# The second product of the cross feed-forward from three passes of rounded parts and rests

## The diff under test

From the first turn of stage D on, the second product takes a rounded hidden part and its rest, and the rounded `w12` and its rest: hidden high by weight high, hidden low by weight high, hidden high by weight low. ScalarE copies each quarter of `b_hT` rounded into `a_hT_hi`, VectorE subtracts and writes the rest in place. The rest of `w12` is loaded each turn from DRAM into the place of `a_split` once the keys are transposed. `w12` is prepared at the end of the third turn, as the others are. Since that place overlaps the last experts' weights, the expert loads are cut in groups; the last up weight and three down weights follow the drain turn's `D.out`. The names of tiles and semaphores (`w12_hi`, `w12_low`, `d_hhi`, `d_hlow`) are added with them.

```diff
--- before.py
+++ after.py
@@ -75,16 +75,23 @@
 PLAN = [a_s(0, 1), a_s(2, 3), ("lengths", "C", 0), ("out", "D", 0), ("out", "D", 1), ("rows", "C", 0)]
-PLAN += [b_s(0, 1, 2, 3), ("weigh", "A", 0), ("distances", "C", 0), ("out", "D", 2), ("expert", "C", 0)]
+PLAN += [b_s(0, 1, 2, 3), ("high", "D", 3), ("low", "D", 2), ("weigh", "A", 0), ("distances", "C", 0)]
+PLAN += [("out", "D", 2), ("expert", "C", 0), ("low", "D", 3)]
 PLAN += [a_s(4, 5), a_s(6, 7), ("weigh", "B", 0), a_s(8, 9), a_s(10, 11), ("weigh", "A", 1), ("out", "D", 3)]
 PLAN += [a_s(12, 13), a_s(14, 15), ("weigh", "A", 2), ("out", "D", 4), b_s(4, 5, 6, 7), ("weigh", "A", 3)]
 PLAN += [("out", "D", 5), ("weigh", "B", 1), ("norm", "A", 0), ("norm", "A", 1), ("norm", "B", 0), ("norm", "B", 1)]
-DRAIN_PLAN = [("lengths", "C", 0)] + [("out", "D", n) for n in range(6)]
-
-
-LAST_B_PLAN = [("lengths", "C", 0), ("out", "D", 0), ("rows", "C", 0), b_s(0, 1, 2, 3), ("distances", "C", 0)]
+OUT_PASSES = [(part, t, j) for parts, js in ((("hh", "lh"), range(4)), (("hh", "lh"), range(4, 6)),
+                                             (("hh", "lh"), range(6, 8)), (("hl",), range(8)))
+              for part in parts for t in range(2) for j in js]
+
+
+DRAIN_PLAN = [("lengths", "C", 0), ("low", "D", 2), ("low", "D", 3)] + [("out", "D", n) for n in range(6)]
+
+
+LAST_B_PLAN = [("lengths", "C", 0), ("out", "D", 0), ("rows", "C", 0), b_s(0, 1, 2, 3), ("high", "D", 3)]
+LAST_B_PLAN += [("low", "D", 2), ("low", "D", 3), ("distances", "C", 0)]
 LAST_B_PLAN += [("out", "D", 1), ("out", "D", 2), ("expert", "C", 0), b_s(4, 5, 6, 7), ("weigh", "B", 0)]
 LAST_B_PLAN += [("out", "D", 3), ("norm", "B", 0), ("weigh", "B", 1), ("out", "D", 4), ("out", "D", 5), ("norm", "B", 1)]
@@ -137,7 +144,7 @@
     BANK_OF[_job] = _bank
     BANKS.setdefault(_bank, []).append(_job)
-SPLIT = ("w11", "w01", "w02",)
+SPLIT = ("w11", "w01", "w02", "w12")
 SPLIT_FROM = 3
 PHASES = [(0, 1, "P"), (1, 1, "PA"), (2, 1, "PAB"), (3, 1, "PABD"), (4, B - 4, "PABDC"), (B, 1, "ABDC"),
@@ -539,12 +548,13 @@
     r2 = doubles(pr, in_pa, {
         "w01": ("w01_hi", [P, C, HID]), "w02": ("w02_hi", [P, J, D]), "a_xnT": ("a_zT_hi", [P, C, S]),
         "a_qk": ("w01_low", [P, C, HID]), "a_p": ("w02_low", [P, J, D]), "a_yT": ("a_zT_low", [P, C, S]),
-        "a_hT": ("a_hT_hi", [P, J, S])})
-    w01_hi, w02_hi, a_zT_hi, w01_low, w02_low, a_zT_low, a_hT_hi = (r2[n] for n in (
-        "w01_hi", "w02_hi", "a_zT_hi", "w01_low", "w02_low", "a_zT_low", "a_hT_hi"))
-    weight = {"w01": w01, "w02": w02, "w11": w11}
-    weight_hi = {"w01": w01_hi, "w02": w02_hi, "w11": w11_hi}
-    low_place = {"w01": w01_low, "w02": w02_low, "w11": w11_low}
+        "a_hT": ("a_hT_hi", [P, J, S]), "a_split": ("w12_low", [P, J, D])})
+    w01_hi, w02_hi, a_zT_hi, w01_low, w02_low, a_zT_low, a_hT_hi, w12_low = (r2[n] for n in (
+        "w01_hi", "w02_hi", "a_zT_hi", "w01_low", "w02_low", "a_zT_low", "a_hT_hi", "w12_low"))
+    d_hT_hi = a_hT_hi
+    weight = {"w01": w01, "w02": w02, "w11": w11, "w12": w12}
+    weight_hi = {"w01": w01_hi, "w02": w02_hi, "w11": w11_hi, "w12": w12_hi}
+    low_place = {"w01": w01_low, "w02": w02_low, "w11": w11_low, "w12": w12_low}
     pr.close()
     under_up = ExitStack()
     up_low = sbuf(under_up, "up_low", [P, E, C, 2 * EH], F32R)
@@ -662,16 +672,28 @@
         for dst, src in later_loads:
             sp.dma_start(dst, src).then_inc(s_later, 16)
-        def load_experts():
-
-            after(sp, "b_xl", B - 1)
-            for e in range(E):
+        def load_up(which):
+
+            for e in which:
                 sp.dma_start(up[:, e], w_view(d["L0_ffn_up_w"][e])).then_inc(s_up[e], 16)
+
+        def load_down(which):
+
+            for e in which:
                 sp.dma_start(down[:, e], w_view(d["L0_ffn_down_w"][e])).then_inc(s_wmoe, 16)
+
+        def parts_out(n):
+
+            name = SPLIT[n]
+            sp.wait_ge(s_hi, n + 1)
+            sp.dma_start(hi_of[name].ap(), made_low[n % 2].bitcast(F32)).then_inc(s_hi_out, 16)
+            sp.wait_ge(s_low, n + 1)
+            sp.dma_start(low_of[name].ap(), made_low[n % 2].bitcast(F32)).then_inc(s_low_out[name], 16)
         def turn(it):
             if it.first == B + 1:
-                load_experts()
+                after(sp, "b_xl", B - 1)
+                load_up(range(E - 1))
             if it.first == SPLIT_FROM:
                 for name in SPLIT:
                     sp.wait_ge(s_low_out[name], 16)
@@ -688,11 +710,11 @@
                     taken(sp, it, "B.ctx")
                 sp.dma_start(c_in[:], of_batch(ctx_tiles, it.batch("A"))).then_inc(sig["b_loaded"], 16)
             if it.first == SPLIT_FROM - 1:
-                for n, name in enumerate(SPLIT):
-                    sp.wait_ge(s_hi, n + 1)
-                    sp.dma_start(hi_of[name].ap(), made_low[n % 2].bitcast(F32)).then_inc(s_hi_out[name], 16)
-                    sp.wait_ge(s_low, n + 1)
-                    sp.dma_start(low_of[name].ap(), made_low[n % 2].bitcast(F32)).then_inc(s_low_out[name], 16)
+                for n in range(3):
+                    parts_out(n)
+            if "D" in it.stages and "A" in it.stages:
+                full(sp, it, f"A.k{T - 1}")
+                sp.dma_start(flat(w12_low[:]).bitcast(F32), low_of["w12"].ap()).then_inc(s_low_in["w12"], 16)
             if "A" in it.stages and it.first >= SPLIT_FROM:
                 full(sp, it, f"A.s{H0 - 1}")
                 sp.dma_start(flat(w01_low[:]).bitcast(F32), low_of["w01"].ap()).then_inc(s_low_in["w01"], 16)
@@ -703,12 +725,20 @@
                 if it.first == SPLIT_FROM - 1:
                     sp.wait_ge(s_low_out["w11"], 16)
                 sp.dma_start(flat(w11_low[:]).bitcast(F32), low_of["w11"].ap()).then_inc(s_low_in["w11"], 16)
+                if it.first == SPLIT_FROM - 1:
+                    parts_out(3)
+            if it.first == B + 2:
+                full(sp, it, "D.out")
+                load_up(range(E - 1, E))
+                load_down((0, 1, E - 1))
             if "C" in it.stages:
                 b = it.batch("C")
                 after(sp, "c_rows", b)
                 rows, skip = (last_rows[:], last_x2[:]) if it.first == B + 3 else (c_rows[:, :, 0:D], c_rows[:, :, D:])
                 sp.dma_start(of_batch(x_rows, b), rows).then_inc(sig["c_stored"], 16)
                 sp.dma_start(of_batch(skip_rows, b), skip).then_inc(sig["c_stored"], 16)
+            if it.first == B + 1:
+                load_down(range(2, E - 1))
         each(sp, turn)
@@ -743,8 +773,8 @@
             for n in which:
                 if n == 0:
                     act.wait_ge(s_w, 4 * C + 3)
-                if n == 2:
-                    act.wait_ge(s_low_out[SPLIT[0]], 16)
+                if n >= 2:
+                    act.wait_ge(s_low_out[SPLIT[n - 2]], 16)
                 copy(made_low[n % 2], flat(weight[SPLIT[n]][:])).then_inc(s_hi, 1)
         def round_up_weights(which):
@@ -796,12 +826,19 @@
                 nc.scalar.activation(b_hT[:, 2 * n + 1], ps[:, S:], ACT.Relu,
                                      bias=b11[:, 2 * n + 1:2 * n + 2]).then_inc(e_sem(f"D.h{n}"), 1)
+            def hidden_hi(n):
+
+                taken(act, it, f"D.h{n}")
+                copy(flat(d_hT_hi[:, 2 * n:2 * n + 2]), flat(b_hT[:, 2 * n:2 * n + 2])).then_inc(sig["d_hhi"], 1)
+
             if it.first == SPLIT_FROM:
-                act.wait_ge(s_low_out[SPLIT[1]], 16)
+                act.wait_ge(s_low_out[SPLIT[3]], 16)
             if Dd:
                 hidden(0)
             if Bb:
                 high("B.q_", b_qh)
+            if Dd:
+                hidden_hi(0)
             if it.first == SPLIT_FROM - 1:
                 round_aside((0,))
@@ -833,13 +870,17 @@
             if Cc and it.first < B + 2:
                 scaled_rows()
             if Dd:
+                hidden_hi(1)
                 hidden(2)
             for t in range(T):
                 if A:
                     evacuate(it, f"A.k{t}", a_kT[:, :, tok(t)],
                              lambda x: x.bitcast(F16).rearrange("p (g s) -> p g s", s=P))
             if Dd:
+                hidden_hi(2)
                 hidden(3)
+                if it.first == B + 2:
+                    hidden_hi(3)
             if it.first == B + 2:
                 round_up_weights(range(4, 6))
                 scaled_rows()
@@ -848,6 +889,8 @@
             for what, st, n in plan_of(it):
                 if st not in it.stages:
                     continue
+                if what == "high":
+                    hidden_hi(n)
                 if what == "lengths" and it.first < B + 3:
                     after(act, "c_rows", c, T)
                     for t in range(T):
@@ -914,6 +957,8 @@
                         nc.scalar.activation(flat(a_hT_hi[:, 2 * n:2 * n + 2]), ps[:], ACT.Relu).then_inc(sig["a_hhi"], 1)
                     else:
```

(53 more changed lines are left out.)

## The computation

```python
def cross(query, key, value):                       # [16, 256, 256] each
    Q, K, V = query @ Wq, key @ Wk, value @ Wv      # 8 heads of 32
    attn1, attn2 = softmax(scores), softmax(scores - 1.0)
    attn_out = ((attn1 - sigmoid(lam) * attn2) @ V) @ Wo
    q_enh = layer_norm(query + attn_out, ln1_g, ln1_b)
    ffn = relu(q_enh @ ffn_w1 + ffn_b1) @ ffn_w2 + ffn_b2   # 256 -> 1024 -> 256
    return layer_norm(q_enh + ffn, ln2_g, ln2_b)
```

## The kernel as it stood

| | |
|---|---|
| time, median of 3 runs | 1292.53 us (1291.69 to 1297.38) |
| profiled execution | 1294.01 us, span 1292.3 us |
| TensorE (PE) busy | 1187.7 us, 92% |
| VectorE (DVE) busy | 846.3 us, 65% |
| ScalarE (ACT) busy | 626.4 us, 48% |
| GpSimd (POOL) busy | 418.1 us, 32% |
| chain that ended last | PE 77%, DVE 10%, ACT 4%, issue 4%, DMA 2% |
| ACT eviction of 128x512 to `a_hT_hi` (L914) | 598 ns each |
| PE idle before the first `weigh` of A in a turn, in all | 8.0 us, released by DVE a_p L1397 |
| turn from 545 to 605 us | PE busy 59.53, DVE 46.06, ACT 34.30, POOL 17.47 of 60.00 us |

### Its profile

The page is one execution under the profiler, slowest core; times in us unless marked ns, Lnnn a source line. Parts: engine busy times, 40 slices in busy tenths (PEclk is TensorE's granted clock), DMA queues, the critical chain, the costliest instruction groups (busy, mean ns, idle before and its releaser), DMA issues.

```text
span 1292.3 us, 29950 instructions
## 1 busy us (share of the span) xinstructions
PE 1187.7 (92%) x9698; PEld 946.5 (73%) x9699; DVE 846.3 (65%) x2167; ACT 626.4 (48%) x1296; POOL 418.1 (32%) x711
## 2 busy tenths in 40 slices
PE   6397999999999999999999999999999726999998
PEld 4274778787877778787878777787877624888886
DVE  3727677687777777776877777777865585333332
ACT  2526364655647474746556464746464531222222
POOL 1410214141323323141413233231412323555554
PEclk9588999999999999999999999999999857999999
DMA  8502520403030312213030303122136501222221
GB/s 263 146 1 115 228 86 30 132 16 114 16 114 16 114 47 82 90 43 127 16 114 16 114 16 114 51 79 99 40 115 220 221 33 37 73 70 77 68 77 46
DMA packets 51769, 112.30 MB, mean 87 GB/s; under 512 B 7333, under 2 KB 38863, under 8 KB 44944
## 3 DMA queue, kind: packets, MB, share of 16 engines
q1 hardware_dynamic: 45456, 96.81, 22.3%
q0 software_dynamic: 5616, 14.43, 3.9%
q10 hardware_dynamic: 656, 0.52, 0.1%
HBM read 89.72 MB, written 22.94 MB: 87 GB/s over the span
## 4 chain that ended last, share of the span: by engine, by line
PE 77%; DVE 10%; ACT 4%; issue 4%; DMA 2%; POOL 1%; SPq 0%; DVEq 0%; ACTq 0%; POOLq 0%
PE bank L1649 69%; PE bank L1684 3%; DVE a_p L1397 2%; PE bank L1850 2%; ACT shared L874 2%; PE bank L2037 1%; DMA rows_skip<-shared 1%; DVE up_low L1189 1%; ACT a_p L869 1%; PE bank L2004 1%; DVE b_ql L1286 1%; POOL shared L994 1%; DVE a_split L1313 0%; DVE a_split L1314 0%; DVE a_split L1312 0%
## 5 line engine op out<-in xcount | busy, mean ns | idle before, releaser
L1649 PE MATMUL bank<-shared 128*128 128x256 f32 (+4 forms) x1728 | 318.9, 376 | 22.4 <-DVE shared L1576 12.2
L1649 PEld LDWEIGHTS bank<-shared 128*128 128x128 f32 (+2 forms) x1728 | 220.4, 167 | 82.4 <-issue 40.3
L1397 DVE TENSOR_TENSOR a_p<-a_p,eb 128x385 f32<-128x385 f32 x256 | 125.9, 556 | 75.6 <-ACT a_p L869 75.6
L1058 POOL TENSOR_SCALAR a_rz<-a_ms 128x2 f32<-128x2 f32 x16 | 3.1, 191 | 407.9 <-ACT a_sq L908 407.9
L869 ACT ACTIVATE a_p<-bank 128x385 f32<-128x385 f32 x256 | 105.1, 504 | 44.4 <-PE bank L1649 44.3
L1612 DVE TENSOR_TENSOR shared<-bank,shared 128x512 f32<-128x512 f32 x39 | 27.0, 692 | 93.5 <-ACT shared L943 93.5
L874 ACT ACTIVATE shared<-bank 128x512 f32<-128x512 f32 x128 | 66.2, 603 | 32.6 <-PE bank L1649 32.5
L1349 DVE TENSOR_REDUCE shared<-bank 128x2 f32<-128x512 f32 x128 | 79.5, 685 | 1.3 <-PE bank L1649 1.3
L1038 POOL TENSOR_TENSOR a_split<-a_sq,a_split 128x256 f16<-128x256 f32 x64 | 42.8, 700 | 104.9 <-ACT a_split L813 104.9
L1649 PE MATMUL bank<-down,shared 128*128 x312 | 73.7, 379 | 0.8 <-ACT shared L945 0.8
L1649 PEld LDWEIGHTS bank<-down,shared 128*128 128x128 f32 x312 | 59.1, 190 | 9.9 <-issue 1.0
(11 more groups left out here) (258 smaller groups left out, 2955.4 us busy)
## 6 DMA issues: line engine op xcount, KB each, us to landing
w_low<-low_w SPq DMA_DIRECT2D x44, 1024.0 KB, 4.8
up<-in_L_ffn_up_w SPq DMA_DIRECT2D x8, 1024.0 KB, 15.0
x_in<-in_x SPq DMA_DIRECT2D x16, 256.0 KB, 2.8
shared<-in_ctx SPq DMA_DIRECT2D x16, 256.0 KB, 3.0
rows_skip<-shared SPq DMA_DIRECT2D x16, 256.0 KB, 6.1
down<-in_L_ffn_down_w SPq DMA_DIRECT2D x8, 512.0 KB, 12.5
rows_x<-shared SPq DMA_DIRECT2D x15, 256.0 KB, 5.8
toep<-a_hT SPq DMA_DIRECT2D x1, 3072.0 KB, 10.2
```

The costliest lines, as they stand in the source:

```text
L1397: tt(a_p[:, n_ % NPA], a_p[:, n_ % NPA], eb[:, n_], ALU.mult).then_inc(sig["a_p"], 1)
L1649: return mm(out, lhsT=lhsT, rhs=rhs, start=first, stop=last, **kw)
```

## A guess before measuring

TensorE was taken as nearly always busy in a steady turn, with the chain of waits through it. 1292.5 less 10 (steady turns) plus 9 (late start), drain even, gave 1291 us, range 1278 to 1303.

## On the chip

| | before | after |
|---|---|---|
| time, median of 6 runs | 1293.2 us (1291.57 to 1299.13) | 1301.57 us (1299.19 to 1305.01) |
| profiled execution, span | 1294.01 us, 1292.3 us | 1301.56 us, 1299.8 us |

A forecast was written before the change was run, and what follows sets the result against it.

The forecast's parts named there:

- 1.3 us less for TensorE in each batch: Second feed-forward product of stage D: 16 full f32 products of 6.9 us become 48 passes of 5.64 us, about 1.3 us less.
- the 20 of the prediction: TensorE work removed over the whole kernel: about 1.3 us a batch, 20 us in 16 batches, not all expected as time.
- Half of it kept in a steady turn: Steady turns: after added copies, subtractions and shrunk eighths before the exponentials, 0.7 us a turn kept, some 10 us in all.
- I count 9 us, as other engines catch up meanwhile: First split turn: rounded w11 comes about 12 us late behind the fourth weight's rest; counted as 9 us lost.
- The three named pieces: Start delay of w11: a 2048-column subtraction near 2.8 us, one transfer out and one in, each at least 4.8 us.
- I take these as even: Drain: four more subtractions before the last sum, against expert loads clearing the row stores earlier; no net change.
- The gain named against it: Drain: the expert loads clear the row stores earlier, set against the four added subtractions; no size of its own.
- The case named as the strongest on the other side: Copies delay the exponentials fully each turn, nothing is kept, the start costs its full 12 us: 1304 us; slower had 0.30.

## Looking back

### Why the prediction held in two terms and failed in two

The main cause of the measured outcome is a one-off chain at the start. The rounded w11, which the first product of stage D needs, is loaded only when the rest of the fourth weight, w12, has gone out, and that rest is made last. The fourth turn took 70.84 us against 58.29, which is 12.55 us and more than the whole loss of 7.5 us in the span. Of these, 10.4 us are the wait itself, and about 2.1 us are work behind it at a lower granted clock. With only this preparation added to the kernel before, the fourth turn took 70.59 us and the time rose from 1292.74 to 1307.57 us. With the other weights' loads freed from it in the changed kernel, the fourth turn fell to 61.02 us and the time from 1301.57 to 1295.11 us.

1. **1.3 us less for TensorE in each batch: right as a price.** An f32 product of 128x256 takes 0.43 us of TensorE, a pass in fp32r 0.1175, so three passes are 0.08 us shorter, 1.3 us in 16 products. In a steady turn TensorE's busy time fell by 1.16 us. In the whole span it fell by 13.8 us and not by the 20 of the prediction; this sum also holds passes at the lower granted clock, in the fourth turn and in the drain. By the Trainium skill, FP8 and Floating Point Precision, TensorE Precision Notes, true FP32 goes through the array in four passes. The trace has a ratio of 3.7, near that.

2. **Half of it kept in a steady turn: the size was right, the reason half wrong.** Forecast were 0.7 us a turn; the period fell from 59.1 to 58.46 us, 0.62. The prediction gave two reasons: pieces of the product that stand ahead of a wait for the exponentials give nothing, and the added copies delay those exponentials. The first fits the trace: where TensorE was busy 1.16 us less in a turn, it was idle 0.55 us more, most of it at two waits, for the scaled exponentials of self-attention (0.40 us, under 0.15 before) and for the exponentials of cross-attention (0.45 us, 0.29 before). The second does not hold. With all four copies and all four subtractions left out the period was 58.42 us, and TensorE still waited 0.45 us for ScalarE's exponentials, which had themselves waited for the scores. That the waits also scale with the length of the exponentials was not tried. The transfer of 1 MB a turn costs nothing either: without it the period was 58.46 us. The total was rounded up: 0.7 us in twelve steady turns are 8.4 us, not 10, and 7.5 us came.

3. **"I count 9 us, as other engines catch up meanwhile": this step failed.** The prediction had the rounded w11 about 12 us late, by a subtraction near 2.8 us and two transfers of at least 4.8 us each, and took 3 us off. No row stood behind the 3 us, and nothing was caught up: the turn was 12.55 us longer, and the turns after it ran at their steady length from the first (58.50 us). That fits TensorE as the engine that bounds those turns, busy 57.48 of 58.49 us. The 12 us came out near the 12.55 in part by luck. The three named pieces measured 2.30, 3.83 and 4.95 us, and the first product of stage D began 10.4 us late, from 158.09 to 168.51 us. What set the start of these pieces was a transfer that the sum does not have: the rounded w12 took 8.74 us to go out, beside another transfer of 1 MB, and VectorE, done with the closing chain, sat idle 2.17 us for it. And the sum has no term for the clock: while TensorE waited 10.27 us, its granted clock fell to 0.50, 1.2 GHz, and the first 12 passes of stage D with the eight matmul records behind them took 5.78 us where they had taken 3.24 before, at 2.4 GHz. That is 2.5 us, of which 0.4 us were won back by the end of the turn.

4. **"I take these as even" for the drain: this step failed too.** From the last turn with stage A to the end it took 2.5 us more. The four rests of the hidden part stood behind four up-weight subtractions of 5.69 us on VectorE, and 40 passes of the product could start only then. They took 6.89 us, 2.2 us more than at the pace of a steady turn, at a granted clock of 0.71 after another wait of TensorE. From the start of the four up-weight subtractions to the sum of stage D it is 13.28 us, against 5.62 before: 7.7 us more. With the rests ahead, in a kernel with the start freed in both cases, that sum came 5.7 us earlier in the drain, and the time went from 1295.11 to 1292.15 us. The gain named against it was there, too: a wait of 11.47 us for a row store behind the expert loads left the chain, and the work behind it stood 4.35 us earlier. That gain was not tried by itself.

In sum, -10 + 9 + 0 was forecast and -7.5 + 12.55 + 2.5 came. Each of the three terms was off by 2.5 to 3.6 us in the same direction, and that turned "no change" into slower. The case named as the strongest on the other side was 1304 us, with a full 12 us at the start and nothing kept in the turns; its first half is what happened.

With the start mostly freed and the drain's order changed, the kernel took 1292.15 us, 0.999 of before (0.9977 to 1.0002), which is not clear of the noise. The steady gain shows in the period, 58.44 us against 59.1, but the start of such a kernel still took 4.6 us more than before.

### What to carry to other kernels

A gain of half a microsecond a turn over a dozen turns (7.5 us here) is no larger than one transfer out and back at the start (3.83 and 4.95 us): list every wait that a loop's first pass gets from a one-off preparation, and let each load wait only for its own data. A long wait of TensorE can cost more than its length; here 2.5 us were added behind 10.27 us of waiting, as the granted clock had fallen by half. Take nothing off such a delay for "catching up" when the engine that waits is the one that bounds the turns after it. Short work on which another engine's long product waits belongs ahead of long work that is needed later, above all in a drain, where nothing else hides the delay.

### What was not expected of the hardware

**A subtraction beside GpSimd.** In the changed kernel the 64 subtractions of 128x512 from two SBUF operands took 677 to 1778 ns, with a median of 693. Two of a turn's four took 2.99 us together. The timelines of DVE and of POOL in that stretch:

```profile
652.12 2.99 DVE L1439 TENSOR_TENSOR a_hT_low<-shared,a_hT_hi 128x512 fp32r<-128x512 f32 x2
```

```profile
651.59 1.29 POOL L1094 TENSOR_TENSOR shared<-shared 128x512 f32<-128x512 f32 x1 [0.18 <-POOL shared L1092]
652.84 1.72 POOL L1098 TENSOR_TENSOR shared<-shared 128x512 f32<-128x512 f32 x1
```

They ran beside two GpSimd operations of the same size, of which the second took 1.72 us, against 1.28 us in the kernel before. By the Trainium skill, SBUF — State Buffer, Summary: rules for kernel authors, when a VectorE operation has two SBUF inputs and a GpSimd one reads SBUF, the second to issue blocks until the first has finished. The trace agrees with that, with 1.6 us over two undisturbed subtractions. Here it cost no time, as the period without the subtractions shows.

**The second turn.** It has the same work in all seven profiled kernels, but took 69.77 us before and 69.78 after the change, 68.33 with the three loads freed, 72.13 to 72.17 in the three kernels with the reordered drain, and 73.83 with the preparation of w12 alone added to the kernel before. Busy times from 64 to 74 us (window; us; PE, PEld, DVE, ACT, POOL busy; granted clock; DMA share; GB/s), in the kernel before and then with that preparation alone:

```profile
64.00:74.00 10.00, 7.98 (x28) 6.09 (x29) 4.06 (x11) 1.99 (x6) 2.37 (x4) 0.78 0.01 2
```

```profile
64.00:74.00 10.00, 8.32 (x20) 6.01 (x21) 3.76 (x10) 1.39 (x5) 2.33 (x4) 0.50 0.01 2
```

With the preparation alone the granted clock stayed at half, 1.2 GHz, through the stretch; in the kernel before it was back at 2.4 GHz for part of it. In both TensorE had sat idle for VectorE near 64 us, 2.17 and 2.81 us. So a turn that no change touched differed by 5.5 us between profiles, which is as much as the differences looked for here; the spans were therefore compared turn by turn. Whether this goes with the kernel or with the single execution is open, as each kernel has one profile; the three kernels with the reordered drain agree within 0.04 us.
